# Inverse roots by one third-order and one Newton step, with one set's operands between them and the row sums of groups 5 to 7 spread among operands

## The diff under test

Three Newton steps become one third-order step (y times a quadratic in v*y*y) and one Newton step, with constants scaled so that the two together give 1/sqrt(v). On VectorE an inverse root of positions becomes a guess and 7 steps instead of a guess and 9; on GpSimd 10 steps instead of 12; the inverse root per channel 5 steps instead of 6. In the second chunk `operands(2)` is issued between the third-order step and the Newton step. The sums of groups 5, 6 and 7 stand between `operands(3)` to `operands(6)`, and `scale(3)` moves with them; the guess of the third chunk comes ahead of `operands(7)` instead of ahead of `operands(4)`.

```diff
+CUBIC_1, CUBIC_0 = -10 / 3, 5.0
+NEWTON_2, NEWTON_0 = -27 / 1024, 9 / 16
...
                     pool.wait_ge(s["guess_ready"], k)
-                    for _ in range(3):
-                        link(pool.tensor_tensor(w, v, y, ALU.mult))
-                        link(pool.tensor_tensor(w, w, y, ALU.mult))
-                        link(pool.tensor_scalar(w, w, -0.5, 1.5, ALU.mult, ALU.add))
-                        link(pool.tensor_tensor(y, w, y, ALU.mult))
+                    link(pool.tensor_tensor(w, v, y, ALU.mult))
+                    link(pool.tensor_tensor(w, w, y, ALU.mult))
+                    link(pool.tensor_scalar(w, w, 1.0, CUBIC_1 / 2, ALU.mult, ALU.add))
+                    link(pool.tensor_tensor(w, w, w, ALU.mult))
+                    link(pool.tensor_scalar(w, w, 1.0, CUBIC_0 - CUBIC_1 ** 2 / 4, ALU.mult, ALU.add))
+                    link(pool.tensor_tensor(y, w, y, ALU.mult))
+                    link(pool.tensor_tensor(w, v, y, ALU.mult))
+                    link(pool.tensor_tensor(w, w, y, ALU.mult))
+                    link(pool.tensor_scalar(w, w, NEWTON_2, NEWTON_0, ALU.mult, ALU.add))
+                    link(pool.tensor_tensor(y, w, y, ALU.mult))
...
-            def rsqrt(y, v, w):
+            def rsqrt(y, v, w, between=None):
...
                 both(lambda y, v, w: rsqrt_guess(y, v), True)
-                for _ in range(3):
-                    both(lambda y, v, w: dve.scalar_tensor_tensor(w, v, -0.5, y, ALU.mult, ALU.mult))
-                    both(lambda y, v, w: dve.tensor_tensor(w, w, y, ALU.mult))
-                    both(lambda y, v, w: dve.scalar_tensor_tensor(y, w, 1.5, y, ALU.add, ALU.mult))
+                both(lambda y, v, w: dve.tensor_tensor(w, v, y, ALU.mult))
+                both(lambda y, v, w: dve.tensor_tensor(w, w, y, ALU.mult))
+                both(lambda y, v, w: dve.scalar_tensor_tensor(w, w, CUBIC_1, w, ALU.add, ALU.mult))
+                both(lambda y, v, w: dve.scalar_tensor_tensor(y, w, CUBIC_0, y, ALU.add, ALU.mult))
+                if between is not None:
+                    between()
+                both(lambda y, v, w: dve.scalar_tensor_tensor(w, v, NEWTON_2, y, ALU.mult, ALU.mult))
+                both(lambda y, v, w: dve.tensor_tensor(w, w, y, ALU.mult))
+                both(lambda y, v, w: dve.scalar_tensor_tensor(y, w, NEWTON_0, y, ALU.add, ALU.mult))
                 dve.wait_ge(dve_step, done[0])
...
-                dve.tensor_scalar(h, v, -0.5, None, ALU.mult)
+                dve.tensor_scalar(h, v, NEWTON_2, None, ALU.mult)
                 link(dve.tensor_scalar(y.bitcast(int32), v.bitcast(int32), -0.5, RSQRT_MAGIC, ALU.mult, ALU.add))
-                for _ in range(3):
-                    link(dve.scalar_tensor_tensor(w, y, h, y, ALU.mult, ALU.mult))
-                    link(dve.scalar_tensor_tensor(y, w, 1.5, y, ALU.add, ALU.mult))
+                link(dve.scalar_tensor_tensor(w, y, v, y, ALU.mult, ALU.mult))
+                link(dve.scalar_tensor_tensor(w, w, CUBIC_1, w, ALU.add, ALU.mult))
+                link(dve.scalar_tensor_tensor(y, w, CUBIC_0, y, ALU.add, ALU.mult))
+                link(dve.scalar_tensor_tensor(w, y, h, y, ALU.mult, ALU.mult))
+                link(dve.scalar_tensor_tensor(y, w, NEWTON_0, y, ALU.add, ALU.mult))
...
-                position_norm(1)
+                position_norm(1, lambda: operands(2))
                 scale(2)
-                operands(2)
                 operands(3)
                 position_sums(5)
+                operands(4)
+                scale(3)
                 position_sums(6)
+                operands(5)
                 position_sums(7)
+                operands(6)
                 position_norm(2)
-                for g in range(1, GROUPS):
+                operands(7)
+                for g in range(2, GROUPS):
                     operands(SPS * g)
                     if g + 2 < GROUPS:
                         scale(g + 2)
```

More of the change, by code:

```diff
@@ L654, in position_sums, with position_norm @@
                     link(dve.tensor_reduce(sums[:, g * RPG:(g + 1) * RPG], by_row(group(square, g)), AX.X, ALU.add))
-                def position_norm(k):
+                def position_norm(k, between=None):
                     at = slice(CHUNKS[k][0] * RPG, CHUNKS[k][1] * RPG)
@@ L659, in position_norm @@
                     if k < 2:
-                        rsqrt(rstd[:, at], var[:, at], newton[:, at])
+                        rsqrt(rstd[:, at], var[:, at], newton[:, at], between)
                     else:
```

## What the kernel has to compute

```python
def _layernorm(x, w, b, eps=1e-5):               # over the 32 channels of a position
    mu, var = mean(x, -1), variance(x, -1)
    return (x - mu) * rsqrt(var + eps) * w + b

def triangle(z, ...):
    zn = _layernorm(z, ln_in_w, ln_in_b)
    a = sigmoid(zn @ Wga + bga) * (zn @ Wla + bla)
    b = sigmoid(zn @ Wgb + bgb) * (zn @ Wlb + blb)
    k = einsum('bimc,bmjc->bijc', a, b)          # layers 1 and 3: 'bikd,bjkd->bijd'
    return sigmoid(zn @ Wgo + bgo) * (_layernorm(k, ln_o_w, ln_o_b) @ Wlo + blo)

def _gn(v):                                      # every channel over all positions
    return (v - mean(v, (1, 2))) / sqrt(var(v, (1, 2)) + eps)

x = x + triangle0(_gn(x))
x = x + triangle1(_gn(x))
x = x + conv2(_gn(x))
x = x + triangle3(_gn(x))
```

## Baseline

| what | value |
|---|---|
| time, median of 3 runs (lowest to highest) | 318.07 us (317.82 to 320.46) |
| the profiled execution's own time | 318.62 us |
| its span in the trace | 316.8 us |
| busy: TensorE, VectorE, ScalarE, GpSimd | 264.6, 216.6, 169.3, 124.5 us |
| share of the chain that ended last: TensorE, VectorE, GpSimd | 63%, 17%, 7% |
| mean granted TensorE clock, as a share of full speed | 0.954 |

### Its profile

The page is one execution under the profiler, slowest core; times in us unless marked ns, Lnnn a source line. Parts: engine busy times, 40 slices in busy tenths (PEclk is TensorE's granted clock), DMA queues, the critical chain, the costliest instruction groups (busy, mean ns, idle before and its releaser), DMA issues.

```text
span 316.8 us, 5378 instructions
## 1 busy us (share of the span) xinstructions
PE 264.6 (84%) x1769; PEld 199.7 (63%) x1769; DVE 216.6 (68%) x591; ACT 169.3 (53%) x323; POOL 124.5 (39%) x159
## 2 busy tenths in 40 slices
PE   2788599999987896899899767989769879999970
PEld 1778255599956683455899447954259635579940
DVE  0569684569459788746693795348987896559655
ACT  2537568775415274686644253145456848875410
POOL 1300069400476000699407650099940018000476
PEclk9979989999997799999999999999998979999995
DMA  7500000000000000000000000000000000000006
GB/s 236 206 0 3 1 0 0 2 2 0 2 2 0 2 0 0 1 2 0 2 0 2 1 0 2 0 3 0 0 0 2 0 1 2 0 2 0 2 33 232
DMA packets 2758, 5.90 MB, mean 19 GB/s; under 512 B 304, under 2 KB 432, under 8 KB 2736
## 3 DMA queue, kind: packets, MB, share of 16 engines
q1 hardware_dynamic: 2448, 4.93, 4.2%
q10 hardware_dynamic: 288, 0.68, 0.6%
HBM read 3.51 MB, written 2.10 MB: 18 GB/s over the span
## 4 chain that ended last, share of the span: by engine, by line
PE 63%; DVE 17%; POOL 7%; issue 6%; ACT 4%; DMA 2%; POOLq 1%; SPq 0%; DVEq 0%; ACTq 0%
PE ps L930 17%; PE ps L971 7%; PE ps L911 7%; PE ps L995 6%; PE ps L979 4%; DVE stats L614 4%; PE ps L923 4%; PE ps L885 4%; DVE ab L783 3%; PE ps L989 3%; PE ps L1065 2%; DMA x<-x_grid 2%; PE ps L1001 2%; POOL strip_raw L431 2%; DVE x L787 2%
## 5 line engine op out<-in xcount | busy, mean ns | idle before, releaser
L930 PE MATMUL ps<-w_folded,square 64*128 64x320 f32 x384 | 66.1, 467 | 13.5 <-DVE ab L685 8.5
L484 ACT ACTIVATE gates<-ps 128x384 f32<-128x384 f32 x96 | 47.0, 491 | 26.9 <-PE ps L930 24.6
L685 DVE TENSOR_TENSOR ab<-ps,gates 128x256 f32<-128x256 f32 x96 | 40.3, 423 | 28.6 <-ACT gates L484 24.3
L930 PEld LDWEIGHTS ps<-w_folded,square 64*128 64x128 f32 x384 | 33.9, 190 | 37.6 <-DVE ab L685 20.6
L393 POOL TENSOR_TENSOR ab<-gates,rstd x22 | 29.1, 1361 | 65.4 <-DVEq L765 65.4
L359 POOL TENSOR_TENSOR newton<-var,rstd 128x48 f32<-128x48 f32 x9 | 3.8, 420 | 83.9 <-DVE rstd L582 83.5
L783 DVE TENSOR_TENSOR ab<-ps,ab 128x512 f32<-128x512 f32 x24 | 16.0, 679 | 20.5 <-PE ps L1001 20.5
L873 PE MATMUL ps<-params,x 128*128 128x128 f32 x96 | 18.3, 338 | 11.7 <-DMA params<-params_dram 4.9
L614 DVE BATCH_NORM_STATS2 stats<-strip_raw 128x6 f32<-128x512 f32 x32 | 20.6, 678 | 10.6 <-ACT strip_raw L466 10.6
L535 ACT ACTIVATE strip_raw<-ps x24 | 14.0, 597 | 24.4 <-PE ps L989 24.4
L995 PE MATMUL ps<-w_out_folded,strip_raw 128*128 128x128 f32 x192 | 26.0, 278 | 1.1 <-ACT strip_raw L535 1.1
(11 more groups left out here) (150 smaller groups left out, 527.8 us busy)
## 6 DMA issues: line engine op xcount, KB each, us to landing
x<-x_grid SPq DMA_DIRECT2D x8, 256.0 KB, 6.8
x_new_grid<-x SPq DMA_DIRECT2D x8, 256.0 KB, 2.0
params<-params_dram SPq DMA_DIRECT2D x1, 713.0 KB, 8.0
params<-params_dram ACTq DMA_DIRECT2D x1, 598.5 KB, 6.3
params<-params_dram ACTq DMA_DIRECT2D x1, 64.0 KB, 4.1
```

What stands on the lines that cost most here:

```text
L484: act.activation(dst, src[:, 0:GATES, :, :], ACT.Sigmoid).then_inc(s["gated"], 1)
L685: dve.tensor_tensor(dst, lin[:, GATES:PROJ, :, :], gate, ALU.mult).then_inc(s["operands"], 1)
L930: last = pe.matmul(ps[:, set_bank(t) + b, 0:FOLDED], strip(z_strips, t)[rows, :], w_folded[rows, :], start=True, stop=True)
```

## Timing with the edit

The kernel now needs 1.4% less time.

The changed kernel takes 314.21 us (median of 4 runs, 313.38 to 314.45), the kernel before 318.05 us (4 runs, 317.82 to 320.46). The ratio is 0.9864, with a 95% interval of 0.9836 to 0.9891: 3.84 us, or 1.4%, faster. The profiled execution of the changed kernel took 314.24 us, with a span of 312.4 us against 316.8 us, so the two traces differ by 4.4 us. The difference is larger than that of the medians because the profiled execution of the kernel before took 318.62 us, 0.57 us above its median.

A forecast was written before the change was run, and what follows sets the result against it. The prediction took VectorE to bound each triangle layer's first projections and TensorE's own pace the rest from group 3. Savings of 3.0 + 1.5 + 0.2 = 4.7 us gave 313.4 us, range 311.4 to 317.0 us.

The forecast's parts named there:

- The start of a triangle layer: First projections, bound by VectorE: the next projection starts about 1.8 us earlier, with 1.0 us kept per layer, 3.0 us in all.
- whatever TensorE gains in that start is kept to the end of the product: Triangle layers from group 3 on: the layer runs at TensorE's own pace, 2.60 us of projections per group plus the turn.
- The risk: Groups 5 to 7: GpSimd gets the third guess 1.5 us later, scales too late, TensorE stalls over 1.5 us per layer; about 320 us.
- The output root: Layer output: two of ten steps go, about 0.27 us each; gate products and addition to x end 0.5 us earlier per layer, 1.5 us.
- The channel root: Inverse root per channel: one step of 0.2 us saved, counting only in layer 2.
- elsewhere filler matmuls on TensorE cover it: Layers other than layer 2: filler matmuls hide the channel root, so its saved step of 0.2 us does not count there.

## Afterwards

### Why the prediction was right, and which terms were not

The prediction was 313.4 us (311.4 to 317.0) with a saving of 4.7 us; 314.21 us and 3.84 us were measured. The direction, the range and the two large mechanisms held. That the sum came so close is partly luck: its terms missed in opposite directions, and TensorE's clock, which was not in it, moved single stages by up to 1.5 us and happened to cancel.

**The main cause: fewer steps in the inverse roots, on VectorE, where TensorE and GpSimd wait for them, and in layer 1 on GpSimd itself.** With the new steps alone, in the old order, the kernel took 315.32 us against 318.51 us for the kernel before beside it, 3.2 us faster, where the full change gave 3.84 us. The new order alone, with three Newton steps, took 317.91 us, a ratio of 0.9981 (0.9946 to 1.0017), no difference that can be told. Counted from a triangle layer's first turn (the transposition of group 0) to its first product, the order alone gained 0.69 us in layer 0 and 0.64 us in layer 3 and lost 0.96 us in layer 1, and there the products then ran 1.66 us longer at a lowered clock.

**The start of a triangle layer, forecast 1.0 us kept in each of three, 3.0 us in all.** The mechanism was right: the projection behind operands(2) came 1.81 us earlier after the guess, where about 1.8 us was forecast, and the turn of group 3 came 1.13, 1.07 and 1.07 us earlier. About 0.44 us of that is the steps and about 0.65 us the order. The step that failed is "whatever TensorE gains in that start is kept to the end of the product". It is kept in layers 0 and 3, where the first product comes 1.11 and 1.07 us earlier after the first turn (37.62 to 36.51 us and 31.70 to 30.63 us). In layer 1 only 0.24 us of 1.07 us arrives (34.22 to 33.98 us). There GpSimd multiplies the operands by a mask, group by group, about 15 us of work that starts only after its own inverse root and scalings, and the product waits for it. The new order hands GpSimd its guess later (12.10 us after the first turn instead of 10.96 us), the shorter root gives that back: the masks start 19.05 us after the first turn, where they started 19.08 us after it. So this term was 1.11 + 0.24 + 1.07 = 2.4 us, not 3.0 us. With the new steps in the old order the first product of layer 1 came after 33.06 us, 0.92 us sooner than in the full change: in that layer the order costs more than it brings.

**The risk was looked for in the wrong consumer.** The forecast's way to a slower kernel was that GpSimd gets its guess 1.5 us later and scales groups 5 to 7 too late for TensorE. The guess did come 1.58 us later with the order alone, but the scaling was in time: in layer 1 the changed kernel's lead at the turn of group 5 is 19.93 - 18.87 = 1.06 us, the same as at group 3. The late guess hurt behind that, at GpSimd's masks. With the order alone the first product of layer 1 came 0.96 us later than in the kernel before; with one of GpSimd's masks cut to a thirty-second in the changed kernel it came 1.6 us earlier.

**The output root, forecast 0.5 us in each of three layers.** Right: 0.46, 0.50 and 0.49 us, 1.45 us in all. They appear in full with the new steps alone and not at all with the order alone. The forecast called this root twice as wide as the input norm's; it is 128x64 against 128x24 per instruction, 2.7 times, and yet a step took 0.27 us (eight steps from 80.33 to 82.50 us in layer 0), as estimated.

**The channel root, forecast 0.2 us and in layer 2 only, "elsewhere filler matmuls on TensorE cover it".** Too small. The fillers are matmuls that TensorE runs only to stay busy while VectorE takes this root, and they cover the root only while they run at 1.2 GHz. At full clock the stage from the mean to the first centring is 4.26 us with the old root and 4.01 us with the new one, and TensorE then waits for VectorE: 0.25 us in layers 1 and 3 as well. In layer 2 the way from its mean to that of layer 3 was 46.41 us before and 46.15 us with the new steps alone. Together 0.8 us. In layers 1 and 3 this is a way of counting: in the kernel before the slow fillers hid the old root, and there the shorter root pays only together with the higher clock.

**TensorE's clock, not in the forecast.** In these two traces it moved stages by as much as the terms above, and almost cancels:

| stage, changed less before | us |
|---|---|
| fillers ahead of the centring in layers 0, 1, 3 at a higher clock (the root's 0.25 us taken off in 1 and 3) | -2.3 |
| the centring itself, partly at 1.2 GHz in layer 0 and behind VectorE in layers 1 and 3 | +0.5 |
| products of layer 1 at 1.2 GHz | +1.5 |
| first matmuls of layer 2 at 1.2 GHz (the root's 0.25 us taken off), and the start of layer 0 | +0.5 |

The sum is +0.2 us, a small loss, and 2.4 + 1.45 + 0.8 - 0.2 = 4.4 us is what lies between the spans. That the fillers' gain is no effect of the new code is seen in another kernel. Windows of TensorE in layer 3 (window, its length, busy time and instructions, granted clock, DMA share, GB/s), first in the kernel before:

```profile
236.00:238.00 2.00, 1.65 (x10) 0.70 0.00 0
238.00:240.00 2.00, 2.00 (x8) 0.50 0.00 0
```

and in the kernel before with only a mask of layer 1 cut, whose layer 3 is the same program and starts 1.4 us earlier:

```profile
236.00:238.00 2.00, 2.00 (x13) 1.00 0.00 0
238.00:240.00 2.00, 1.53 (x11) 1.00 0.00 0
```

The same instructions took 4.26 us instead of 5.21 us from the mean to the first centring, after a wait of 2.57 us in both. In the changed kernel with the sums of groups 5 to 7 put together again in layer 1 alone, the same stretch of layer 3 took 6.67 us at 1.2 GHz, where 4.00 us was measured without that edit. So a dip can appear or go when the stages ahead of it move. The page "TensorE: Matmul & The Clock Gate" of the Trainium skill states, in "What's actually happening", that the point at which the clock changes depends on a phase that does not start with the kernel. The 5.21 and 4.26 us of the same instructions fit that, but do not show what the phase is tied to.

The slow product of layer 1 is less clear: it follows a wait of 2.49 us in the changed kernel and of 3.25 us with the order alone, while waits of 0.2 to 1.7 us there left the clock up in the five others. The windows of the changed kernel at that place (busy time of TensorE, its weight loads, VectorE, ScalarE and GpSimd, then the granted clock):

```profile
146.00:149.00 3.00, 0.51 (x4) 0.11 (x2) 0.98 (x1) 0.00 (x0) 3.00 (x3) 0.93 0.00 0
149.00:152.00 3.00, 3.00 (x14) 3.00 (x15) 0.00 (x0) 0.84 (x2) 2.35 (x2) 0.50 0.02 5
152.00:155.00 3.00, 3.00 (x29) 3.00 (x28) 2.57 (x5) 2.65 (x6) 0.00 (x0) 1.00 0.00 0
```

TensorE is nearly idle, then runs 14 matmuls in 3 us, then 29. That the longer wait brought the dip fits all seven traces at this place, but it is not shown: in layer 3 a wait of 2.57 us came with a dip in one kernel and without one in another.

### What to carry to other kernels

Shorten what an in-order engine does ahead of the instruction that others wait for, and follow each consumer of it separately: here TensorE, GpSimd's gate products and GpSimd's masks all hung on VectorE's roots, and the order that helped the first delayed the third. A lead at the front of a stage counts only if the wait that ends the stage is on the same engine; look at what releases the stage's last consumer before the gain is carried to the sum. When changes of one or two microseconds move TensorE's idle stretches, compare stage by stage at equal granted clock, since dips of the clock shifted single stages here by 1 to 1.5 us, and in one case by 2.7 us.

### What the runs showed of the hardware

**A mask on VectorE stands still while GpSimd's runs.** VectorE's multiplication of 128 x 768 elements with two SBUF operands took 0.96 us without a large GpSimd mask beside it, and 1.44 to 2.41 us with one; a GpSimd mask that takes 2.06 us alone took 2.75 us with VectorE's in its way. The page "SBUF — State Buffer" of the Trainium skill, in the section "SBUF: two separate sides", states that such a VectorE instruction with two SBUF inputs and a GpSimd instruction that reads SBUF take a shared pair of ports as an exclusive lock for the whole instruction; the traces agree, with 2.41 against 0.96 us. The engine whose record ends last before a wait is then not always the one that set it: in the kernel before, the product waited for VectorE's mask by the record, and came 1.4 us earlier when one of GpSimd's masks was cut.

**The same kernel differs by more than the sought effect.** The six runs of the changed kernel with the cut mask lay between 310.74 and 314.48 us with mean clocks of 0.977 and 0.958, while 15 of the 18 compared runs of the kernel before beside it lay between 317.99 and 318.89 us. A kernel can fall into one pattern of clock dips or into several.
